# A mixture-of-experts layer: the gate weighting of expert outputs moves from GpSimd to VectorE

## Chip, cores and metric

The kernel runs on one core of a Trainium2 chip. The metric is the device time of one execution in microseconds, smaller is better. TensorE (PE) multiplies matrices into PSUM, ScalarE (ACT), VectorE (DVE) and GpSimd (POOL) work elementwise, and GpSimd also issues the indirect DMAs that gather and scatter rows by index. SyncE (SP) issues the plain loads. The engines run their own instruction queues in order and wait for one another by semaphores.

## What is computed

A cross-attention block with a residual, followed by a mixture of 16 experts of which each token uses two. Only the expert part matters here:

```
h = gelu(einsum('ecd,edf->ecf', packed, w1) + b1[:, None, :])
expert_out = einsum('ecf,efd->ecd', h, w2) + b2[:, None, :]
eflat = expert_out.reshape(E * capacity, d)
gathered = eflat[clip(slot, 0, E * capacity - 1)]
w = (gates.reshape(-1) * kept)[:, None]
out = (gathered * w).reshape(tokens, k, d).sum(axis=1)
x = x + tanh(g_ffn[0]) * out
```

E = 16, d = 512, the hidden size is 2048, capacity = 640 rows per expert. All is float32, and a product is made of three products of split operands (high and low parts).

## The kernel before

The attention phase runs over 8 groups of 512 tokens and writes x to `out`, its normalised rows to `xn_dram` and, per expert slot, a table entry of token number and gate (already times tanh of g_ffn). The change does not touch that phase.

The expert phase is a loop over the 16 experts on every engine. An expert's 640 slots are ST = 5 tiles of 128 rows, its hidden size 16 units u of 128 columns. How many rows TensorE works on is chosen per expert from the number of taken slots, in steps of 64 rows: 4, 5, 6, 7, 8 or 10 (`ARMS`). So experts differ in length.

- SyncE's queue: `load_weights` brings w1 and w2 for one pair of units, four pairs ahead (L519), after the buffer was split. The bias row b2 of the expert, broadcast to 128 partitions in `b2_sb`, is loaded behind pair 4 (L534), in the last expert behind all weights (L541).
- ScalarE's queue: it rounds the weights to their high parts (w1_high, w2_high), applies GELU from PSUM twice for h_f and h_h (L790, L791) and turns the next expert's rows (`rows_hi`).
- VectorE's queue: for each unit w2_low, hidden_lo and w1_low make the low parts (L1472, L1487, L1466). Behind the last unit come take_b1, one w2_low, five `rows_lo` for the next expert (L1478), then five times `add_bias`: it waits for TensorE's last product of tile i and writes `y_sb = psum + b2_sb` (L1497). A last w2_low follows, and then the next expert's `hidden_lo(e, 0)`. This one is two operations: the first 512 columns, which release TensorE's first down product (`down_first`, semaphore first_split), and the other 256.
- TensorE's queue: `up` and `down` for each unit, one behind the other. At an expert's start it is up(0), up(1), down_first; the latter writes y's banks 0 to 4 anew, and the order of VectorE's queue guarantees that add_bias has read them.
- GpSimd's queue: at an expert's start it copies the table `tab_next` to `tab_cur` (L629, semaphore tab_taken), loads the next table and gathers the next expert's rows (L619). Then, for each tile, it waits for y_biased, multiplies the rows by the gate, a scalar per partition (`y_w = y_sb * tab_cur[:, i, 1]`, L639), waits for its own result and issues the indirect DMA that adds the rows of `y_w` to `out` (L642). When all five have landed it releases `y_free` and begins the next expert.

Of the kernel before, what the change touches and what calls it, by code (L numbers as in the profile page):

```python
# [17 lines left out]
F32 = mybir.dt.float32  # L18
# [3 lines left out]
ALU = mybir.AluOpType  # L22
# [3 lines left out]
P = 128  # L26
# [172 lines left out]
def build(nc, x, ctxT, gx, gf, wqT, bq, wkT, bk, wvT, bv, woT, bo, rwT, rb, w1, b1, w2, b2, out):  # L199
# [4 lines left out]
    with ctx:  # L204
        def sem(name):
            return ctx.enter_context(nc.semaphore(name))
# [13 lines left out]
        with ExitStack() as one:  # L220
            def sb(name, shape, dt=F32):
                return one.enter_context(nc.sbuf_tensor(name, shape, dt))
# [74 lines left out]
        with ExitStack() as two:  # L297
            def sb(name, shape, dt=F32):
                return two.enter_context(nc.sbuf_tensor(name, shape, dt))

            raw1 = sb("raw_w1", [P, NRAW, UPL * D])
            raw2 = sb("raw_w2", [P, NRAW, UPL * D])
            w1_h = sb("w1_h", [P, UPL, DC, P], F32R)
            w1_l = sb("w1_l", [P, UPL, DC, P], F32R)
            w2_h = sb("w2_h", [P, UPL, D], F32R)
            w2_l = sb("w2_l", [P, UPL, D], F32R)
            xg = sb("xg", [P, ST, D])
            xT_h = sb("xT_h", [P, DC, CAP], F32R)
            xT_l = sb("xT_l", [P, DC, CAP], F32R)
            h_f = sb("h_f", [P, UPL, ROW])  # L310
            h_h = sb("h_h", [P, UPL, ROW], F32R)
            h_l = sb("h_l", [P, UPL, ROW], F32R)
            y_sb = sb("y_sb", [P, ST, D])
            y_w = sb("y_w", [P, ST, D])
            spare = sb("spare", [P, 1])
            b2_sb = sb("b2_sb", [P, D])
            b1_cur = sb("b1_cur", [P, FU])
            tab_next = sb("tab_next", [P, ST, 2], I32)
            tab_cur = sb("tab_cur", [P, ST, 2], I32)
# [61 lines left out]
        first_split = sem("first_split")  # L381
        even_down = sem("even_down")
        odd_rows = sem("odd_rows")
        y_biased = sem("y_biased")
        y_free = sem("y_free")
        y_weighted = sem("y_weighted")
        b2_loaded = sem("b2_loaded")
# [61 lines left out]
        def _(sp):  # L449
# [80 lines left out]
            with sp.Fori(0, E - 1) as e:  # L530
                for pair in range(PAIRS):
                    ahead = pair + NRAW
                    load_weights(e + ahead // PAIRS, ahead % PAIRS, e * FU + UPL * (pair + 1))
                    if pair == NRAW:  # L534

                        sp.dma_start(b2_sb[:], b2[bass.ds(e, 1), :].broadcast_to([P, D])).then_inc(b2_loaded, 16)
            for pair in range(PAIRS - NRAW):
                load_weights(E - 1, pair + NRAW, (E - 1) * FU + UPL * (pair + 1))

            load_weights(E - 1, 0, (E - 1) * FU + UPL * (PAIRS - NRAW + 1))  # L540
            sp.dma_start(b2_sb[:], b2[E - 1:E, :].broadcast_to([P, D])).then_inc(b2_loaded, 16)  # L541


        @block.gpsimd
        def _(pool):
# [82 lines left out]
            with pool.Fori(0, E) as e:  # L628
                pool.tensor_copy(tab_cur[:], tab_next[:]).then_inc(tab_taken, 1)  # L629
                pool.wait_ge(tab_taken, e + 1)  # L630
                for i in range(ST):
                    pool.wait_ge(gathered[i], 16 * e + 16)
                load_table(e + 1)
                pool.wait_ge(xg_turned, ST * (e + 1))
                gather(e + 1)

                for i in range(ST):
                    wait_apart(pool, y_biased, e * ST + i + 1)
                    pool.tensor_scalar(y_w[:, i, :], y_sb[:, i, :], tab_cur[:, i, 1:2].bitcast(F32), None,  # L639
                                       ALU.mult).then_inc(y_weighted, 1)  # L640
                    wait_apart(pool, y_weighted, e * ST + i + 1)
                    pool.indirect_dma_start(  # L642
                        out=out[:, :], out_offset=bass.IndirectOffsetOnAxis(ap=tab_cur[:, i, 0:1], axis=0),
                        in_=y_w[:, i, :], in_offset=None, compute_op=ALU.add).then_inc(added, 16)
                pool.wait_ge(added, (e + 1) * (16 * ST))
                pool.sem_inc(y_free, 1)
# [475 lines left out]
        def _(dve):  # L1122
# [369 lines left out]
                dve.wait_ge(h_gelu, e * FU + (UPL + u + 1))  # L1492
                low(slice(NARROW if u == 0 else 0, ROW)).then_inc(h_split, 1)

            def add_bias(e, i):
                dve.wait_ge(odd_rows, e * (PAIRS * ST) + (PAIRS - 1) * ST + i + 1)
                dve.tensor_tensor(y_sb[:, i, :], psum[:, i, :], b2_sb[:], ALU.add).then_inc(y_biased, 1)  # L1497

            dve.sem_inc(w1_split, UPL)
            dve.sem_inc(w2_split, UPL)  # L1500
# [8 lines left out]
            with dve.Fori(0, E) as e:  # L1509
                for u in range(UPL):  # L1510
                    hidden_lo(e, u)
                    w1_low(u + UPL, e)
                for u in range(UPL, FU):
                    w2_low(u, e)
                    hidden_lo(e, u)
                    w1_low(u + UPL, e)
                take_b1(e + 1)
                w2_low(FU, e)
                for i in range(ST):
                    rows_lo(e + 1, i)  # L1520
                dve.wait_ge(b2_loaded, 16 * e + 16)
                dve.wait_ge(y_free, e + 1)
                for i in range(ST):
                    add_bias(e, i)
                w2_low(FU + 1, e)


# [43 lines left out]
```

## Time and profile before

| | us |
| --- | --- |
| median of 3 runs | 2003.94 |
| lowest and highest | 2002.36, 2005.83 |
| the profiled execution | 2001.98 |
| its span in the trace | 2000.2 |
| TensorE busy | 1860.4 |
| ScalarE busy | 1128.9 |
| VectorE busy | 1075.5 |
| GpSimd busy | 628.9 |

The span runs from the first to the last event in the trace, and the execution's own time is 1.8 us more. Busy time says how much of the span an engine works, not whether anyone waits for it. For that the trace has the waits (who stood still until whose result), the chain that ended last, and the instructions of a stretch in order of time. Times in those are microseconds from the span's start; behind an instruction, in brackets, stands how long its engine idled before it and what ended that.

### The profile page before, as it was taken

How to read it: one execution, taken by the hardware profiler on the slowest of the kernel's cores; microseconds unless marked ns; L12 is line 12 of the kernel's file. 1: busy time of each engine (PE TensorE's matmuls, PEld its weight loads, DVE VectorE, ACT ScalarE, POOL GpSimd, SP SyncE). 2: the span in 40 equal slices, each digit the busy share in tenths (PEclk: the TensorE clock that was granted, in tenths of full speed). 3: DMA queues.
4: the chain of work that ended last, by engine and by line, in shares of the span. 5: the costliest groups of instructions: out<-in, count | busy, mean ns of one | idle time of the engine just before them, and what ended most of it. 6: DMA issues, size and time to landing. Idle time of an engine off the chain costs nothing.

```text
span 2000.2 us, 30343 instructions
## 1 busy us (share of the span) xinstructions
PE 1860.4 (93%) x9780; PEld 1563.7 (78%) x9781; DVE 1075.5 (54%) x2151; ACT 1128.9 (56%) x2422; POOL 628.9 (31%) x430
## 2 busy tenths in 40 slices
PE   6899999996399999999999999999999999999994
PEld 4677777773297889889988988888888888998893
DVE  6578888866255443563365355554545455337432
ACT  3777777773165544674475457665555555448442
POOL 0333555553403040323053123422314041305403
PEclk8999999998599999999999999999999999999997
DMA  6022221112434351454254326535435353326512
GB/s 226 22 85 85 78 81 63 62 53 94 129 132 128 125 130 70 116 174 115 89 164 130 115 75 193 154 103 152 122 125 130 116 145 108 109 89 188 153 47 26
DMA packets 83988, 225.01 MB, mean 112 GB/s; under 512 B 12578, under 2 KB 13218, under 8 KB 83955
## 3 DMA queue, kind: packets, MB, share of 16 engines
q1 hardware_dynamic: 63042, 181.18, 25.8%
q0 software_dynamic: 20912, 43.42, 11.2%
q8 instruction: 17, 0.28, 0.1%
q14 instruction: 17, 0.13, 0.0%
HBM read 184.04 MB, written 40.52 MB: 112 GB/s over the span
## 4 chain that ended last, share of the span: by engine, by line
PE 80%; DVE 9%; issue 5%; ACT 4%; POOL 2%; DMA 1%; DVEq 0%; POOLq 0%; SPq 0%; ACTq 0%
PE banks L831 14%; PE banks L833 13%; PE banks L832 13%; PE banks L1039 11%; PE banks L1040 11%; PE banks L1041 11%; ACT prob L678 2%; PE banks L1010 2%; PE banks L893 1%; PE banks L905 1%; DVE y_sb L1497 1%; DVE stats L1158 1%; DVE x L1242 1%; DMA slot_table<-entry,dest 1%; POOL slot_table L573 1%
## 5 line engine op out<-in xcount | busy, mean ns | idle before, releaser
L1487 DVE TENSOR_TENSOR h_l<-h_f,h_h 128x768 fp32r<-128x768 f32 (+2 forms) x272 | 253.6, 936 | 656.3 <-ACT h_h L791 655.9
L790 ACT ACTIVATE h_f<-banks,b_cur 128x768 f32<-128x768 f32 (+2 forms) x272 | 235.5, 866 | 467.1 <-PE banks L833 467.0
L831 PE MATMUL banks<-xT_h,w_h 128*128 128x384 f32 (+4 forms) x1344 | 445.2, 331 | 7.2 <-issue 5.9
L639 POOL TENSOR_SCALAR y_w<-y_sb,tab_cur 128x512 f32<-128x512 f32 x80 | 183.7, 2297 | 842.0 <-DVE y_sb L1497 842.0
L833 PE MATMUL banks<-xT_h,w_l 128*128 128x384 f32 (+4 forms) x1344 | 444.1, 330 | 0.0
L832 PE MATMUL banks<-xT_l,w_h 128*128 128x384 f32 (+4 forms) x1344 | 443.4, 330 | 0.0
L1039 PE MATMUL banks<-w_h,h_h 128*128 128x512 f32 (+1 forms) x1008 | 400.7, 397 | 6.6 <-DVE h_l L1487 6.2
L1040 PE MATMUL banks<-w_l,h_h 128*128 128x512 f32 (+1 forms) x1008 | 394.6, 392 | 0.0
L1041 PE MATMUL banks<-w_h,h_l 128*128 128x512 f32 (+1 forms) x1008 | 393.2, 390 | 0.0
L831 PEld LDWEIGHTS banks<-xT_h,w_h 128*128 128x128 f32 x1344 | 254.8, 190 | 33.4 <-issue 6.8
L832 PEld LDWEIGHTS banks<-xT_l,w_h 128*128 128x128 f32 x1344 | 254.9, 190 | 17.2
L833 PEld LDWEIGHTS banks<-xT_h,w_l 128*128 128x128 f32 x1344 | 254.8, 190 | 10.6
L780 ACT ACTIVATE w_h<-raw_w 128x512 fp32r<-128x512 f32 x258 | 162.9, 632 | 142.4 <-PE banks L1041 140.8
L791 ACT ACTIVATE h_h<-banks,b_cur 128x768 fp32r<-128x768 f32 (+2 forms) x272 | 233.2, 857 | 0.0
L1041 PEld LDWEIGHTS banks<-w_h,h_l 128*128 128x128 f32 (+1 forms) x1008 | 184.4, 183 | 46.8
L1472 DVE TENSOR_TENSOR w_l<-raw_w,w_h 128x512 fp32r<-128x512 f32 x258 | 183.2, 710 | 67.7 <-ACT w_h L780 59.8
L1039 PEld LDWEIGHTS banks<-w_h,h_h 128*128 128x128 f32 (+1 forms) x1008 | 184.7, 183 | 42.9 <-DVE h_l L1487 8.7
L1040 PEld LDWEIGHTS banks<-w_l,h_h 128*128 128x128 f32 (+1 forms) x1008 | 184.8, 183 | 35.7
L678 ACT ACTIVATE prob<-banks,nmax 128x128 f32<-128x128 f32 x512 | 180.3, 381 | 44.3 <-DVE nmax L1221 43.9
L579 POOL TENSOR_TENSOR prob<-prob,rinv 128x1024 f32<-128x1024 f32 x64 | 121.4, 1897 | 257.7 <-DVE rinv L1229 257.7
L1466 DVE TENSOR_TENSOR w_l<-raw_w,w_h 128x512 fp32r<-128x512 f32 x258 | 185.0, 717 | 0.6 <-ACT w_h L768 0.2
L768 ACT ACTIVATE w_h<-raw_w 128x512 fp32r<-128x512 f32 x258 | 162.7, 631 | 11.4 <-DVEq L1460 11.4
(153 smaller groups left out, 2319.4 us busy)
## 6 DMA issues: line engine op xcount, KB each, us to landing
raw_w<-in_w SPq DMA_DIRECT2D x258, 512.0 KB, 4.1
out_rows<-x SPq DMA_DIRECT2D x37, 256.0 KB, 3.1
x_sb<-in_x SPq DMA_DIRECT2D x8, 1024.0 KB, 6.3
xr<-in_x SPq DMA_DIRECT2D x8, 1024.0 KB, 8.2
xn_rows<-xn SPq DMA_DIRECT2D x32, 256.0 KB, 2.1
b_sb<-in_b SPq DMA_DIRECT2D x16, 256.0 KB, 4.5
xg<-xn_rows,tab_next POOLq DMA_INDIRECT x85, 4.3
xn_rows<-x SPq DMA_DIRECT2D x5, 256.0 KB
```

Source lines behind the costliest of these rows:

```text
L639: pool.tensor_scalar(y_w[:, i, :], y_sb[:, i, :], tab_cur[:, i, 1:2].bitcast(F32), None, ALU.mult).then_inc(y_weighted, 1)
L678: ins = act.activation(prob[:, j % 2, h, :], psum[:, 2 * (j % 2) + bank, (h % HQ) * KEYS:(h % HQ + 1) * KEYS], ACT.Exp, bias=nmax[:, j % 2 ...
L790: act.activation(h_f[:, u % 2, cols], h_filling(u)[:, cols], ACT.Gelu, bias=bias)
L791: return act.activation(h_h[:, u % 2, cols], h_filling(u)[:, cols], ACT.Gelu, bias=bias)
L831: pe.matmul(dst, ah, bh, start=(i == 0), stop=False)
L832: pe.matmul(dst, ah, bl, start=False, stop=False)
L833: ins = pe.matmul(dst, al, bh, start=False, stop=(i == n - 1))
L1039: pe.matmul(y, hh, wh, start=first, stop=False, skip_group_check=not first)
L1040: pe.matmul(y, hh, wl, start=False, stop=False, skip_group_check=not first)
L1041: ins = pe.matmul(y, hl, wh, start=False, stop=True, skip_group_check=not first)
L1466: dve.tensor_tensor(w1_l[:, n], raw1[:, r, n * D:(n + 1) * D].rearrange("p (c n) -> p c n", c=DC), f32(w1_h[:, n]), ALU.subtract).then_inc ...
L1487: return dve.tensor_tensor(h_l[:, u % 2, cols], h_f[:, u % 2, cols], f32(h_h[:, u % 2, cols]), ALU.subtract)
```

## The change

```diff
-            y_sb = sb("y_sb", [P, ST, D])
+            b2_w = sb("b2_w", [P, ST, D])
...
     load_weights(e + ahead // PAIRS, ahead % PAIRS, e * FU + UPL * (pair + 1))
-    if pair == NRAW:
+    if pair == 0:
         sp.dma_start(b2_sb[:], b2[bass.ds(e, 1), :].broadcast_to([P, D])).then_inc(b2_loaded, 16)
...
 for i in range(ST):
-    wait_apart(pool, y_biased, e * ST + i + 1)
-    pool.tensor_scalar(y_w[:, i, :], y_sb[:, i, :], tab_cur[:, i, 1:2].bitcast(F32), None,
-                       ALU.mult).then_inc(y_weighted, 1)
     wait_apart(pool, y_weighted, e * ST + i + 1)
     pool.indirect_dma_start(
...
-            def add_bias(e, i):
+            def weigh_bias(e, i):
+                if i == 0:
+                    dve.wait_ge(b2_loaded, 16 * e + 16)
+                    dve.wait_ge(tab_taken, e + 1)
+                dve.tensor_scalar(b2_w[:, i, :], b2_sb[:], tab_cur[:, i, 1:2].bitcast(F32), None, ALU.mult)\
+                    .then_inc(bias_weighted, 1)
+
+            def weigh_rows(e, i):
                 dve.wait_ge(odd_rows, e * (PAIRS * ST) + (PAIRS - 1) * ST + i + 1)
-                dve.tensor_tensor(y_sb[:, i, :], psum[:, i, :], b2_sb[:], ALU.add).then_inc(y_biased, 1)
+                dve.scalar_tensor_tensor(out=y_w[:, i, :], in0=psum[:, i, :], scalar=tab_cur[:, i, 1:2].bitcast(F32),
+                                         in1=b2_w[:, i, :], op0=ALU.mult, op1=ALU.add).then_inc(y_weighted, 1)
...
     w1_low(u + UPL, e)
+    if 0 <= u - FU // 2 < ST:
+        weigh_bias(e, u - FU // 2)
...
-                dve.wait_ge(b2_loaded, 16 * e + 16)
+                dve.wait_ge(bias_weighted, ST * e + ST)
                 dve.wait_ge(y_free, e + 1)
                 for i in range(ST):
-                    add_bias(e, i)
+                    weigh_rows(e, i)
```

So (y + b2) * gate becomes y * gate + b2 * gate. The second product, `b2_w`, depends on the table and the bias row alone and is made for one tile in each of the units 8 to 12. In the last expert the bias row is loaded behind its first pair of weights.

GpSimd, end of an expert, before: two of the five tiles, with the wait for the last addition.

```order
L639 TENSOR_SCALAR y_w<-y_sb,tab_cur 128x512 [waits y_biased]
L642 DMA out_rows<-y_w,tab_cur 4736x512 [waits y_weighted]
L395 REGISTER_ALU
L639 TENSOR_SCALAR y_w<-y_sb,tab_cur 128x512 [waits y_biased]
L642 DMA out_rows<-y_w,tab_cur 4736x512 [waits y_weighted]
L645 REGISTER_ALU
L628 REGISTER_ALU [waits added]
```

And after, the same stretch (`wait_apart` is the register line):

```order
L640 DMA out_rows<-y_w,tab_cur 4736x512 [waits y_weighted]
L395 REGISTER_ALU
L640 DMA out_rows<-y_w,tab_cur 4736x512 [waits y_weighted]
L643 REGISTER_ALU
L629 REGISTER_ALU [waits added]
```

GpSimd's queue has the adding DMAs alone there, each behind VectorE's result.

VectorE in the middle of an expert, units 8 and 9, after (before, the rows of L1497 are not there; `b_w` is b2_w):

```order
L1485 TENSOR_TENSOR h_l<-h_f,h_h 128x768 [waits h_gelu]
L1464 TENSOR_TENSOR w_l<-raw_w,w_h 128x512 [waits w1_hi]
L1495 REGISTER_ALU
L1497 TENSOR_SCALAR b_w<-b_sb,tab_cur 128x512 [waits tab_taken,b2_loaded]
L1470 TENSOR_TENSOR w_l<-raw_w,w_h 128x512 [waits w2_hi]
L1490 REGISTER_ALU
L1485 TENSOR_TENSOR h_l<-h_f,h_h 128x768 [waits h_gelu]
L1464 TENSOR_TENSOR w_l<-raw_w,w_h 128x512 [waits w1_hi]
L1497 TENSOR_SCALAR b_w<-b_sb,tab_cur 128x512
```

One operation per unit stands between w1_low and the next w2_low, for five units.

VectorE at the end of an expert, the last rows_lo and the first tiles, before:

```order
L1478 TENSOR_TENSOR xT_l<-banks,xT_h 128x4x128 [waits xg_hi]
L1496 ISA [waits y_free,b2_loaded]
L1497 TENSOR_TENSOR y_sb<-banks,b_sb 128x512 [waits odd_rows]
L1496 REGISTER_ALU
L1497 TENSOR_TENSOR y_sb<-banks,b_sb 128x512 [waits odd_rows]
```

And after:

```order
L1476 TENSOR_TENSOR xT_l<-banks,xT_h 128x4x128 [waits xg_hi]
L1529 ISA
L1501 ISA [waits y_free,bias_weighted]
L1502 SCALAR_TENSOR_TENSOR y_w<-banks,tab_cur,b_w 128x512 [waits odd_rows]
L1501 REGISTER_ALU
L1502 SCALAR_TENSOR_TENSOR y_w<-banks,tab_cur,b_w 128x512 [waits odd_rows]
```

The five operations keep their place and their wait for TensorE; their form is another.

## Rows read from the trace of the kernel before

**Rows 1.** The page's first part: busy time, share and instructions of each engine.
```profile
PE 1860.4 (93%) x9780; PEld 1563.7 (78%) x9781; DVE 1075.5 (54%) x2151; ACT 1128.9 (56%) x2422; POOL 628.9 (31%) x430
```

**Rows 2.** Waits over the whole span: engine, line, releaser: total us, times, longest.
```profile
POOL y_w L639 <- DVE y_sb L1497: 842.0, 16, 81.1
...
PE banks L1039 <- DVE h_l L1487: 6.2, 4, 2.1
```

**Rows 3.** The chain that ended last, its end: start us, us, what.
```profile
1972.77 0.69 DVE y_sb L1497
1973.67 1.58 POOL y_w L639
...
1977.97 1.64 POOL y_w L639
...
1980.44 1.60 POOL out_rows L642
...
1992.50 1.59 POOL out_rows L642
```

**Rows 4.** DMA from 1960 to 2001 us (queue: packets, MB, engines' share); L642's landing times.
```profile
q0 software_dynamic: 720, 1.31, 25.4%
...
out_rows<-y_w,tab_cur POOLq DMA_INDIRECT x5, 5.0
...
DMA to landing us min/median/max: 4.5/5.3/7.9
```

**Rows 5.** Timeline of VectorE and GpSimd near 516 us: start, us, engine, line.
```profile
515.91 0.17 DVE L1335 TENSOR_SCALAR trash_f<-trash_f 128x8 f32<-128x8 f32 x1
...
516.89 0.96 POOL L573 DMA_INDIRECT slot_table<-entry,dest  x1 [8.19 <-DVE trash_f L1335]
518.15 0.96 POOL L573 DMA_INDIRECT slot_table<-entry,dest  x1 [0.30 <-issue]
```

**Rows 6.** VectorE's groups by line and form: count, busy us, mean ns, idle before.
```profile
L1497 DVE TENSOR_TENSOR y_sb<-banks,b_sb 128x512 f32<-128x512 f32 x80 | 49.2, 681 | 0.0
...
L1242 DVE SCALAR_TENSOR_TENSOR x<-banks,tanh_gx,xr 128x512 f32<-128x512 f32 x32 | 23.9, 748 | 21.1 <-PE banks L833 21.0
...
L1345 DVE TENSOR_SCALAR v_cur<-v_all 128x512 f32 x5 | 2.0, 410 | 0.0
...
L1436 DVE TENSOR_SCALAR bo_sb<-bo_sb,tanh_gx 128x512 f32<-128x512 f32 x1 | 0.5, 489 | 1.1 <-ACT tanh_gf L750 1.1
```

**Rows 7.** Timeline at three borders between experts: VectorE, GpSimd and TensorE.
```profile
825.54 3.07 DVE L1497 TENSOR_TENSOR y_sb<-banks,b_sb 128x512 f32<-128x512 f32 x5
828.53 0.68 DVE L1472 TENSOR_TENSOR w_l<-raw_w,w_h 128x512 fp32r<-128x512 f32 x1
829.13 1.02 DVE L1487 TENSOR_TENSOR h_l<-h_f,h_h 128x512 fp32r<-128x512 f32 x2
830.06 1.39 DVE L1466 TENSOR_TENSOR w_l<-raw_w,w_h 128x512 fp32r<-128x512 f32 x1
...
828.88 1.86 POOL L642 DMA_INDIRECT out_rows<-y_w,tab_cur  x1 [0.87 <-DVE y_sb L1497]
...
829.87 0.50 PE L1039 MATMUL banks<-w_h,h_h 128*128 128x512 f32 x1 [1.40 <-DVE h_l L1487]
...
1255.45 0.37 PE L833 MATMUL banks<-xT_h,w_l 128*128 128x448 f32 x1
1255.87 0.50 PE L1039 MATMUL banks<-w_h,h_h 128*128 128x512 f32 x1
...
1514.71 1.06 DVE L1487 TENSOR_TENSOR h_l<-h_f,h_h 128x512 fp32r<-128x512 f32 x2
...
1515.84 0.39 PE L1039 MATMUL banks<-w_h,h_h 128*128 128x512 f32 x1
```

**Rows 8.** Timeline in the expert of 256 rows: VectorE at unit 8, GpSimd's table copy.
```profile
1832.03 0.96 DVE L1487 TENSOR_TENSOR h_l<-h_f,h_h 128x768 fp32r<-128x768 f32 x1 [0.80 <-ACT h_h L791]
...
1832.61 0.43 POOL L629 COPY tab_cur<-tab_next 128x10 int32<-128x10 int32 x1 [4.08 <-DMA out_rows<-y_w,tab_cur]
```

More of the change, by code:

```diff
@@ L383, in build @@
         odd_rows = sem("odd_rows")
-        y_biased = sem("y_biased")
+        bias_weighted = sem("bias_weighted")
         y_free = sem("y_free")
@@ L538, in _ @@
                 load_weights(E - 1, pair + NRAW, (E - 1) * FU + UPL * (pair + 1))
+                if pair == 0:
+                    sp.dma_start(b2_sb[:], b2[E - 1:E, :].broadcast_to([P, D])).then_inc(b2_loaded, 16)
             load_weights(E - 1, 0, (E - 1) * FU + UPL * (PAIRS - NRAW + 1))
-            sp.dma_start(b2_sb[:], b2[E - 1:E, :].broadcast_to([P, D])).then_inc(b2_loaded, 16)
         @block.gpsimd
```

## The prediction

> **What bounds the kernel now.** I read the engines' busy shares first: TensorE is busy for 93% of the span, GpSimd for 31% [rows 1]. GpSimd's busy time is therefore no argument by itself. Next I read who waited for whom. GpSimd's weighing (L639) found its input late by 842 us in 16 waits, one per expert: it idles until VectorE's bias addition arrives. TensorE waited for VectorE's first hidden rows (h_l) in four places, 6.2 us together [rows 2]. So in the middle of the experts GpSimd is hidden, and two places are left to look at: the end of the last expert, where nothing runs beside GpSimd, and the border between experts, where VectorE's queue can be late for TensorE.
>
> The end is read in the chain that ended last [rows 3]. From 1973.67 to 1994.09 us it is GpSimd alone: weigh, short gap, issue the adding transfer, weigh again. From the second issue (1980.44) to the fifth (1992.50) there are three periods of 4.02 us. One period is a weighing of 1.64, a gap of about 0.80 and an issue of 1.59. After the fifth issue begins its transfer takes 5.0 us to land [rows 4], that is until 1997.5; 2.7 us of closing work follow up to 2000.2. The profiled execution took 2001.98 us as a whole.
>
> **The end, after the change.** The weighing leaves GpSimd, so the first issue waits for VectorE's first weigh_rows and the others come behind one another.
> First issue: VectorE began its first addition at 1972.77 [rows 3]. With the fused operation at 748 ns [rows 6] the tile is there at 1973.52. From a finished VectorE entry (515.91 plus 0.17) to the first table scatter that waits for it (516.89) were 0.81 us [rows 5], so the first issue starts at 1974.33.
> Later issues: transfers that are issued without work between them start after a gap of 0.30 us [rows 5]. An adding issue itself takes 1.59 to 1.60 [rows 3], the first of a group 1.86 [rows 7]. The fifth then starts at 1974.33 + 1.86 + 0.30 + 3 x 1.89 = 1982.16, 10.3 us before 1992.50. VectorE needs 3.1 us for five additions today [rows 7] and some 3.4 for five fused operations, so it is never late.
> Transfers: today each has the DMA engines to itself. In the last 41 us the software queue used 25.4% of them [rows 4], 10.4 us for five tiles or 2.08 each. Back to back they could become the bound, since 2.08 is more than 1.89. First data after the first issue's end at 1976.19, last one 4 x 2.08 later at 1984.51, against 1994.09 today: 9.6 us.
> The two bounds lie close together and I take **10.0 us** saved. If the 0.80 us gap that now stands before an adding issue belongs to that kind of issue and not to the weighing before it, the fifth starts at 1974.33 + 1.86 + 0.80 + 3 x 2.39 = 1984.16, 8.3 us saved. I take 0.30, because the table scatters too wait for a semaphore and have it.
>
> **The border between experts.** weigh_rows replaces add_bias in the same place of VectorE's queue, five per expert. The addition from PSUM takes 681 ns; the nearest fused operation, also 128x512 with PSUM, SBUF and a per-partition scalar, takes 748 [rows 6]. Five of them add 5 x 0.067 = 0.34 us ahead of the first hidden rows of the next expert.
> The Trainium skill, page "VectorE: DVE Perf Modes", section on the TRN2 errata, gives 120 + 512 cycles at 0.96 GHz for any PSUM-source operation of this size, which is an estimate of 658 ns for both forms; by that the border would cost nothing and the time would be 1993.9. The rows have 681 and 748, and the measurement decides.
> Who waits: at 829.87 TensorE starts the down product 1.40 us late, directly behind h_l, which VectorE began at 829.13 without a pause after w_l, itself directly behind the five additions [rows 7]. There the 0.34 us go to the end in full. I found this in three experts of five steps of 64 rows (825, 1005, 1185 us) and one of four (1803). In two experts of seven steps (1251 and 1336 us) the down product starts 0.42 us after the matmul before it, where the steps are 0.20: already late, so in full as well [rows 7]. An h_l of this size takes 0.69 like the w_l ahead of it (two inputs, 128x512): from 829.13 to 829.82, and 0.05 us later TensorE starts. In the three experts of 512 rows the down product starts at 1515.84, and h_l's first half, begun at 1514.71, is there at 1514.71 + 0.69 + 0.05 = 1515.45, 0.39 us early [rows 7]. That just hides 0.34. The larger experts have more room. Sum: 6 x 0.34 = **2.0 us** lost; between 0 (no difference in form) and 3 if the three of 512 rows lose theirs too.
>
> **The mid-expert work.** weigh_bias is one scalar multiplication SBUF to SBUF per tile, at u = 8 to 12. The rows bound it by 410 ns (scalar written in the instruction) and 489 (scalar from memory) [rows 6]; I take 489, 2.4 us per expert. It stands between w1_low(u + 2) and w2_low(u + 1). The tightest expert is the one of 256 rows before 1858 us: its VectorE pauses 0.80 us per unit before h_l, waiting for ScalarE [rows 8]. The operation fits in, w2_low moves by up to 0.49 inside that pause, h_l does not move. Cost nothing; without that cover it would be 5 x 0.49 per expert. Its wait for tab_taken holds VectorE only if GpSimd copies the table late. In that same expert the copy started at 1832.61, just when VectorE was at h_l(8), begun at 1832.03 [rows 8]; today that would be tight, but the copy stands behind the five scatters and moves forward by some 8 us with them. The bias row's load moves from behind pair 4 to behind pair 0 of SyncE's queue; half an expert lies between it and its reader, some 24 us even in the shortest (1803.6 to 1858.2), and the weight loads behind it are four pairs ahead of need. Zero.
>
> **The sum.** -10.0 + 2.0 = -8.0 us. Against the profiled execution: 2001.98 to 1994.0. That execution was 2 us under the median of the runs, which is 2003.94, so I forecast **1995.9** for the median.
>
> **Rivals.**
> 1. The gap of 0.80 stays: 8.3 saved, 2.0 lost, 1997.6. For it: every adding issue of today has it. Against: each of these follows a weighing.
> 2. Adding transfers disturb each other. Over the whole run their landing took 4.5 to 7.9 us [rows 4]; if the last one needs 7.9 in place of 5.0, 7.1 are saved and 2.0 lost: 1998.8.
> 3. Relief reaches TensorE. Beside y_w a w_l operation took 1.39 us in place of 0.69 [rows 7]; without y_w such stretches end. But the four waits of TensorE, 6.2 us in all, hang on h_l operations that were not stretched, so I see nothing beyond about 2 us: 1993.9. The Trainium skill, page "SBUF — State Buffer", section "Who interferes with whom", says that VectorE's second port is shared with GpSimd under an exclusive lock, and that an operation with two SBUF inputs meets it. The trace agrees with the doubled w_l, and by the rule these stretches go altogether.
> 4. It doesn't shorten the end: an adding issue waits until the transfer before it has landed, as today nothing shows two of them in flight in this loop. Five at 5.0 us: the fifth starts at 1974.33 + 20.0 = 1994.3, 1.8 later than now; with the border +3.8, 2007.7. Against: table scatters go out every 1.26 us [rows 5].
> 5. Slower: the scatters now begin while weigh_rows 3 to 5 run, and if an issue held these up as y_w held w_l, by 0.70 each, a border would grow by 2.1 + 0.34 = 2.44 us. Six borders in full and three less 0.39: 20.8 us, less 10.0: 2014.7. It decides from a growth of 1.24 us per border. Against: at 829.13 h_l ran beside an adding issue (from 828.88) at its plain length [rows 7], and the 80 bias additions, five per expert with y_w beside some, all took about 681 ns.
>
> **Chances and range.** Forecast 0.61, rival 1 0.13, rival 2 0.08, rival 3 0.06, rival 4 0.04, rival 5 0.04, 0.04 for what I don't name (split between same and slower). A measurement of this kernel tells some 0.2%, 4 us, from no change. Faster by more: the forecast and rivals 1 to 3, 0.88. Same: rival 4 and half of the rest, 0.07. Slower: 0.05. The range takes in the bounds of the end (8.3 to 10.3, or 7.1), of the border (0 to 3) and some 1.5 us for the median itself: 1992.5 to 1999.5.
>
> **What would show it.** GpSimd has no weighing left, and its five last issues start within 8 us of one another (1.89 to 2.1 apart; 2.4 is rival 1, 5 is rival 4). The last issue starts 10 us nearer to TensorE's end. VectorE's fused operation has about 748 ns, the bias weighing 410 to 489. TensorE's waits for h_l go from 6.2 to some 7.6 us, in the same four places, and VectorE's pauses in mid-expert shrink by the new operation. I am wrong if these waits grow by over a microsecond each, if TensorE gets new waits in mid-expert, or if the last transfer lands over 6 us after its issue.

## The result and the profile after

| | before | after |
| --- | --- | --- |
| median of 6 runs each, us | 2004.26 | 1996.10 |
| lowest and highest | 2002.36, 2005.83 | 1992.81, 1998.14 |
| ratio, with its 95% interval | | 0.9958 (0.9945 to 0.9971) |
| profiled execution, us | 2001.98 | 1995.18 |

The change saves 8.2 us of 2004. First the page of the changed kernel: busy time, share and instructions of each engine, and one queue's packets, MB and share of the DMA engines.

```profile
PE 1857.8 (93%) x9780; PEld 1561.3 (78%) x9781; DVE 1090.5 (55%) x2231; ACT 1128.7 (57%) x2422; POOL 478.9 (24%) x350
...
q0 software_dynamic: 20912, 43.42, 10.4%
```

Against [rows 1], GpSimd has lost its 80 multiplications and 150 us of busy time; VectorE has gained 80 operations and 15 us. That 150 us bought 8 us says again that GpSimd was hidden nearly everywhere. What counts is the end and the borders.

**The end.** The timeline of GpSimd from 1977 us on (start, us, engine, line, operation, in brackets its idle time before and what ended it), under it VectorE's row there:

```profile
1977.00 1.64 POOL L640 DMA_INDIRECT out_rows<-y_w,tab_cur  x1 [84.27 <-DVE y_w L1502]
1978.94 1.88 POOL L640 DMA_INDIRECT out_rows<-y_w,tab_cur  x1 [0.30 <-DVE y_w L1502]
1981.13 1.55 POOL L640 DMA_INDIRECT out_rows<-y_w,tab_cur  x1 [0.30 <-issue]
1982.99 1.55 POOL L640 DMA_INDIRECT out_rows<-y_w,tab_cur  x1 [0.30 <-issue]
1984.85 1.55 POOL L640 DMA_INDIRECT out_rows<-y_w,tab_cur  x1 [0.30 <-issue]
```

```profile
1975.40 3.38 DVE L1502 SCALAR_TENSOR_TENSOR y_w<-banks,tab_cur,b_w 128x512 f32<-128x512 f32 x5
```

Measured from VectorE's first operation on the finished tiles, the fifth issue started 19.73 us later before (1972.77 to 1992.50, [rows 3]) and 9.45 later now (1975.40 to 1984.85): 10.28 sooner. From the fifth issue's start to the end of the span it was 7.70 us (to 2000.2), and is 8.55 now (to 1993.4). So the tail went from 27.43 to 18.00 us, 9.4 less. The stretch behind the last issue grew because that transfer landed later: 5.6 us after its issue, 4.8 before. For the five of the tail together the trace of after has (before: 4.8/5.0/5.1)

```profile
DMA to landing us min/median/max: 4.7/5.3/5.6
```

**The borders.** The groups of VectorE by line and form (count, busy us, mean ns, idle before):

```profile
L1502 DVE SCALAR_TENSOR_TENSOR y_w<-banks,tab_cur,b_w 128x512 f32<-128x512 f32 x80 | 54.0, 742 | 0.0
L1497 DVE TENSOR_SCALAR b_w<-b_sb,tab_cur 128x512 f32<-128x512 f32 x80 | 38.8, 485 | 0.0
```

and TensorE's first down product at three borders, in its timeline (320, 448 and 256 rows):

```profile
832.41 0.51 PE L1037 MATMUL banks<-w_h,h_h 128*128 128x512 f32 x1 [1.70 <-DVE h_l L1485]
...
1259.37 0.50 PE L1037 MATMUL banks<-w_h,h_h 128*128 128x512 f32 x1 [0.34 <-DVE h_l L1485]
...
1812.15 0.50 PE L1037 MATMUL banks<-w_h,h_h 128*128 128x512 f32 x1 [2.35 <-DVE h_l L1485]
```

The fused operation takes 742 ns against the addition's 681 [rows 6]: five of them, 0.31 us. The waits grew by just that: 1.40 to 1.70 at the three borders into experts of 320 rows, 2.05 to 2.35 at the one of 256, and at the two of 448 rows the step from the start of the matmul before to the down product's went from 0.42 us to 0.71. At the three of 512 rows this step stayed at 0.23. That is 6 x 0.30 = 1.8 us, all at the places named.

A third row tells what the waits' sums don't. For one expert after another I compared the stretch from one border to the next, and they differ by these 0.3 us and by at most 0.15 otherwise, but for one: the expert of 256 rows took 53.30 us after and 54.60 before, 1.3 less although its border's wait is 0.30 longer. The granted clock tells why. Stretches of that border before (window, its length, PE busy and count, PEld, DVE, ACT, POOL, then the clock, the DMA share, GB/s):

```profile
1808.00:1809.00 1.00, 1.00 (x3) 0.84 (x4) 1.00 (x2) 1.00 (x2) 1.00 (x2) 0.60 0.36 74
1809.00:1810.00 1.00, 1.00 (x4) 0.73 (x3) 1.00 (x2) 0.67 (x2) 1.00 (x1) 0.50 1.01 360
1810.00:1811.00 1.00, 1.00 (x6) 0.90 (x5) 1.00 (x2) 0.41 (x1) 1.00 (x1) 0.50 0.91 283
1811.00:1812.00 1.00, 1.00 (x8) 1.00 (x8) 0.96 (x2) 0.22 (x1) 0.69 (x1) 0.69 1.02 344
```

and after:

```profile
1812.00:1813.00 1.00, 0.85 (x4) 0.70 (x5) 1.00 (x3) 1.00 (x3) 1.00 (x1) 1.00 0.91 156
1813.00:1814.00 1.00, 1.00 (x7) 0.87 (x6) 0.88 (x2) 0.78 (x3) 1.00 (x1) 1.00 0.70 115
```

In the execution of before TensorE came out of its wait of 2.05 us at 0.50, the 1.2 GHz level, and did only 3 to 6 matmuls a microsecond; in the one of after it came out of a wait of 2.35 at 1.00, with 7. The prediction had no term for this.

**Mid-expert.** The end of an expert's scatters now lies nearer its start. GpSimd's waits for the landing (62.6 us in all before), and the landing times of L640's transfers over the whole run:

```profile
POOL tab_cur L630 <- DMA out_rows<-y_w,tab_cur: 106.6, 15, 8.1
```

```profile
DMA to landing us min/median/max: 4.7/8.1/10.4
```

In the expert of 256 rows the table copy starts at 1828.44, 20.9 us after the first weigh_rows (1807.52); before it was 29.0 after the first add_bias (1832.61 against 1803.56). So it is 8.1 us sooner, and the first weigh_bias, at 1836.30, finds the table ready. Its timeline shows what such operations do to VectorE there:

```profile
1836.30 0.62 DVE L1497 TENSOR_SCALAR b_w<-b_sb,tab_cur 128x512 f32<-128x512 f32 x1
1836.84 0.67 DVE L1470 TENSOR_TENSOR w_l<-raw_w,w_h 128x512 fp32r<-128x512 f32 x1
1837.65 0.96 DVE L1485 TENSOR_TENSOR h_l<-h_f,h_h 128x768 fp32r<-128x768 f32 x1
...
1840.75 0.96 DVE L1485 TENSOR_TENSOR h_l<-h_f,h_h 128x768 fp32r<-128x768 f32 x1 [0.54 <-ACT h_h L789]
```

The pause of 0.80 before h_l [rows 8] is 0.54 at one unit and gone at another. TensorE has no wait of 0.1 us or more for h_l in the units with a weigh_bias. The cover is thinner, but it holds.

### The profile page after: what moved, and what is told of

Same layout as the page of the kernel before. It is cut to its first block, busy times and chain, and to the rows that moved or that the text cites. A ratio compares the mean times of both kernels' runs of the same rounds, so it can differ in the third digit from the quotient of the medians.

```text
span 1993.4 us, 30295 instructions
## 1 busy us (share of the span) xinstructions
PE 1857.8 (93%) x9780; PEld 1561.3 (78%) x9781; DVE 1090.5 (55%) x2231; ACT 1128.7 (57%) x2422; POOL 478.9 (24%) x350
## 4 chain that ended last, share of the span: by engine, by line
PE 80%; DVE 9%; issue 5%; ACT 4%; DMA 1%; POOL 1%; DVEq 0%; SPq 0%; POOLq 0%; ACTq 0%
PE banks L829 14%; PE banks L831 13%; PE banks L830 13%; PE banks L1037 11%; PE banks L1038 11%; PE banks L1039 11%; ACT prob L676 2%; PE banks L1008 2%; PE banks L891 1%; PE banks L903 1%; DVE y_w L1502 1%; DVE stats L1156 1%; DMA slot_table<-entry,dest 1%; DVE x L1240 1%; POOL slot_table L574 1%
## 5 line engine op out<-in xcount | busy, mean ns | idle before, releaser
L1485 DVE TENSOR_TENSOR h_l<-h_f,h_h 128x768 fp32r<-128x768 f32 (+2 forms) x272 | 247.1, 911 | 650.9 <-ACT h_h L789 650.0
L640 POOL DMA_INDIRECT out_rows<-y_w,tab_cur x80 | 144.2, 1803 | 994.8 <-DVE y_w L1502 980.1
L1470 DVE TENSOR_TENSOR w_l<-raw_w,w_h 128x512 fp32r<-128x512 f32 x258 | 177.7, 689 | 58.3 <-ACT w_h L778 53.2
L1464 DVE TENSOR_TENSOR w_l<-raw_w,w_h 128x512 fp32r<-128x512 f32 x258 | 176.8, 685 | 0.9 <-ACT w_h L766 0.2
```

The lines of the kernel that those rows point to most:

```text
L1464: dve.tensor_tensor(w1_l[:, n], raw1[:, r, n * D:(n + 1) * D].rearrange("p (c n) -> p c n", c=DC), f32(w1_h[:, n]), ALU.subtract).then_inc ...
L1470: dve.tensor_tensor(w2_l[:, n], raw2[:, r, n * D:(n + 1) * D], f32(w2_h[:, n]), ALU.subtract).then_inc(w2_split, 1)
L1485: return dve.tensor_tensor(h_l[:, u % 2, cols], h_f[:, u % 2, cols], f32(h_h[:, u % 2, cols]), ALU.subtract)
```

## The experiments

All runs below have before's runs on their own chip beside them. Two numbers from each trace help where medians scatter. **Head** is the time from the span's start to the first down product at the third border (829.87 us before [rows 7], 832.41 after): the attention phase, the table and the first three experts. **Rest** is from there to the span's end (2000.2 - 829.87 = 1170.3 before, 1993.4 - 832.41 = 1161.0 after). It holds the thirteen experts left, with twelve borders, and the tail.

### GpSimd keeps a multiplication of the same length

```diff
 wait_apart(pool, y_weighted, e * ST + i + 1)
+pool.tensor_scalar(dead[:, i, :], y_w[:, i, :], tab_cur[:, i, 1:2].bitcast(F32), None,
+                   ALU.mult).then_inc(dead_done, 1)
+wait_apart(pool, dead_done, e * ST + i + 1)
 pool.indirect_dma_start(
```

> The changed kernel, but GpSimd again multiplies each 128x512 tile by the gate before it issues the tile's adding transfer; the product goes to a buffer that nobody reads. VectorE is as in the changed kernel. My theory (the gain is GpSimd's work between the last issues): the five last issues stand 4.0 us apart again, the last one starts some 20 us after VectorE's first weigh_rows in place of 9.45, and the time is 9 to 11 us above the changed kernel's 1996.1, at 2005 to 2007, a little above the kernel before because the fused operation's 0.3 us per border stays. Rival (the gain comes from VectorE or from the earlier bias, and GpSimd's work was hidden): the time stays within 2 us of 1996.1. In the 256-row expert the matmuls after the border show whether the clock falls with GpSimd's work or not: if contention had cost TensorE time there, it is back; if it is the clock, either can be.

Measured: 2007.34 us, ratio 1.0026 (1.0015 to 1.0037), 11.2 above the changed kernel's median and just over the expected range. The last issues, in GpSimd's timeline:

```profile
1991.71 1.59 POOL L645 DMA_INDIRECT out_rows<-y_w,tab_cur  x1 [0.81 <-POOL dead L642]
1992.80 2.13 POOL L642 TENSOR_SCALAR dead<-y_w,tab_cur 128x512 f32<-128x512 f32 x1
1995.73 1.59 POOL L645 DMA_INDIRECT out_rows<-y_w,tab_cur  x1 [0.80 <-POOL dead L642]
```

The period is 4.02 us again, as in [rows 3], and the tail 27.5. The gap of 0.80 stands behind a multiplication only, never between two bare issues. So the whole gain at the end comes from taking the multiplication out of GpSimd's row, and none of it from VectorE's fused operation. This run also tests the relief from contention (the prediction's third rival). VectorE's w_l operations, 685 and 689 ns in the changed kernel, go back to means of 707 to 716 ns here. TensorE's waits for h_l at the borders are the changed kernel's (1.70 at 830.62), and every stretch from border to border behind the second border is too, except the one of the expert of 256 rows. That one is 2.2 us longer. Its clock fell, which costs 1.5 (below), and it has two new waits for h_l, in mid-expert (8.1 us in 6 waits became 8.8 in 8):

```profile
1817.89 0.47 PE L1042 MATMUL banks<-w_h,h_h 128*128 128x512 f32 x1 [0.18 <-DVE h_l L1490]
...
1824.19 0.47 PE L1042 MATMUL banks<-w_h,h_h 128*128 128x512 f32 x1 [0.43 <-DVE h_l L1490]
```

The h_l operations before them ran beside a multiplication of GpSimd's and took 1.09 and 1.33 us in place of 0.96. So slower VectorE operations in mid-expert cost nothing in the longer experts, and 0.6 us in the shortest. The kernel before, whose GpSimd multiplied too, has no such wait in its profile. The profiled execution is 9.8 us over the changed kernel's: 9.5 in the tail, 2.2 in this expert, less 1.8 of the head.

### A plain addition in place of the fused operation

```diff
-dve.scalar_tensor_tensor(out=y_w[:, i, :], in0=psum[:, i, :], scalar=tab_cur[:, i, 1:2].bitcast(F32),
-                         in1=b2_w[:, i, :], op0=ALU.mult, op1=ALU.add).then_inc(y_weighted, 1)
+dve.tensor_tensor(y_w[:, i, :], psum[:, i, :], b2_w[:, i, :], ALU.add).then_inc(y_weighted, 1)
```

> The changed kernel with a plain addition (psum + b2_w) in place of the fused weigh_rows; the gate on the expert's own rows is left out. My theory (the fused form's extra 60 ns, five times, lies on the path at six borders): the operation takes 681 ns in place of 742, TensorE's waits for the first hidden rows go back from 1.70 to 1.40 us in the three experts of 320 rows and from 2.35 to 2.05 in the one of 256, the two of 448 rows lose their 0.3, and the time falls by 1.8 us to some 1994.3. Rival (the border is set by something else, such as ScalarE's GELU): waits and time stay, 1996.1.

Measured: 1993.35 us, ratio 0.9955 (0.9941 to 0.9969). The form and the wait:

```profile
L1502 DVE TENSOR_TENSOR y_w<-banks,b_w 128x512 f32<-128x512 f32 x80 | 49.2, 681 | 0.0
```

```profile
PE banks L1037 <- DVE h_l L1485: 6.2, 4, 2.0
```

Both are those of before, and the four waits are 1.39, 1.40, 1.40 and 2.05 again. The stretches into the six short experts are each 0.30 shorter than the changed kernel's. So the whole loss at the borders is the form's extra 61 ns. The median can't show 1.8 us; the rest of the span (1158.9 against 1161.0) does.

### The five weigh_bias directly before weigh_rows

```diff
-                    if 0 <= u - FU // 2 < ST:
-                        weigh_bias(e, u - FU // 2)
...
                 for i in range(ST):
                     rows_lo(e + 1, i)
+                for i in range(ST):
+                    weigh_bias(e, i)
```

> The changed kernel with the five weigh_bias operations directly ahead of the five weigh_rows in place of units 8 to 12. My theory (mid-expert they are covered by VectorE's pauses, at the border they are not): each adds 0.40 us to the border, 2.0 together. At the six borders where TensorE already waits all of it counts (12 us), at the three of 512 rows about 1.9 (6 us), at the end 2.0, at the borders with more room less: 2016 to 2022. TensorE's waits at the 320-row borders become 3.7 us. Rival (their place does not matter, or mid-expert they cost as much): 1996 to 1998.

Measured: 2026.43 us, ratio 1.0123 (1.0106 to 1.0139), above the expected range.

```profile
PE banks L1037 <- DVE h_l L1485: 27.2, 9, 4.6
```

Nine waits in place of six: 3.90 at the borders of 320 rows, 4.55 at the one of 256, 2.5 at those of 448 and 1.96 at those of 512, which had none. From the second border to the last the experts took 1295.8 us, against 1265.7 in the changed kernel. Of these 30 us the waits are 19.1 (27.2 less 8.1). Most of the rest is the clock, at the four borders with the longest waits and at one of 512 rows. Behind the 3.90 us wait at 834.72 the trace has

```profile
836.00:838.00 2.00, 2.00 (x6) 1.30 (x6) 1.07 (x2) 0.00 (x0) 1.90 (x1) 0.52 0.93 237
838.00:839.00 1.00, 1.00 (x8) 0.85 (x7) 0.00 (x0) 0.43 (x1) 0.79 (x1) 1.00 0.95 252
```

and the experts of 320 rows became 3.7 us longer with 2.2 us more of waiting, the one of 256 rows 4.75 longer. Of the three borders of 512 rows, with the same wait of 1.96 us in one execution, the clock fell behind the first alone, and the expert there became 3.8 us longer, the other two 2.2:

```profile
1448.50:1452.00 3.50, 3.46 (x9) 2.74 (x10) 2.39 (x4) 0.33 (x1) 2.92 (x2) 0.56 0.84 230
1541.70:1545.00 3.30, 3.29 (x14) 2.72 (x15) 2.36 (x4) 0.50 (x2) 2.89 (x2) 1.00 0.80 193
```

The expectation had counted the waits and not the clock. The place in the middle is thus worth some 30 us to this change: it is what makes the product of bias and gate free.

### Scatters without the addition

```diff
-                        in_=y_w[:, i, :], in_offset=None, compute_op=ALU.add).then_inc(added, 16)
+                        in_=y_w[:, i, :], in_offset=None).then_inc(added, 16)
```

> The changed kernel with the scatters writing their rows in place of adding them to out; the addition is left out. My theory (the end is set by the adding issue, 1.55 to 1.88 us each, and by the adding transfer): an issue takes 0.95 us as the gathers' does, the five start 1.26 us apart, the last one 6.6 us after VectorE's first weigh_rows in place of 9.45, and the transfers land sooner: 3 to 4 us less, 1992 to 1993. Rival (an issue of this shape costs the same without the addition): 1996.1, the issues 1.85 apart.

Measured: 1990.11 us, ratio 0.9939 (0.9924 to 0.9954).

```profile
1976.88 1.01 POOL L640 DMA_INDIRECT out_rows<-y_w,tab_cur  x1 [92.34 <-DVE y_w L1502]
...
1982.04 0.97 POOL L640 DMA_INDIRECT out_rows<-y_w,tab_cur  x1 [0.30 <-issue]
```

An issue takes 0.97 us in place of 1.55, so the fifth starts 6.8 us behind the first weigh_rows in place of 9.45, and the span ends 6.4 us later in place of 8.55. The tail is 13.1 us, 4.9 less. The issues came as expected; it was more in all because the end came 2.2 us sooner, where the expectation had left about 1 us for it. In the changed kernel the tail hangs on GpSimd's row of issues and on what follows the last of them.

### What a border waits for: shortening VectorE's row

TensorE's wait at a border is the length of a row of VectorE's operations: five weigh_rows, one w2_low, then the first h_l. In four kernels I took operations out of that row. Moving the conversion:

```diff
                 for i in range(ST):
                     weigh_rows(e, i)
-                w2_low(FU + 1, e)
...
+                    w2_low(1, e)
```

where the added line stands in hidden_lo(e, 0), between the half that releases TensorE and the other half; the first expert's conversion, ahead of the loop, moves to that place too.

> The changed kernel, but the second of the two w2 conversions that stood between the last weigh_rows of an expert and the first hidden operation of the next is put behind that first hidden operation. Theory (VectorE's row of operations at a border is what TensorE waits for): the hidden operation comes 0.5 to 0.6 us sooner at each border, so the waits fall from 1.70 to 1.10 (three 320-row experts), from 2.35 to 1.75 (256 rows) and from about 0.3 to nothing (two of 448 rows): 3 x 0.6 + 0.6 + 2 x 0.3 = 3.0 us below the changed kernel, about 1993, ratio to the kernel before 0.994. Rival (the first hidden operation is held by ScalarE's function or the matmuls of the up step, not by the conversions): waits as in the changed kernel, 1996, ratio 0.996. Second rival (the later place of the conversion makes the second half of w2's use wait): a new wait of TensorE inside the first units, over 1998.

Pulling two weigh_rows ahead, into VectorE's pauses between the copies:

```diff
-                for i in range(ST):
+                for i in range(3):
                     rows_lo(e + 1, i)
...
-                for i in range(ST):
+                weigh_rows(e, 0)
+                rows_lo(e + 1, 3)
+                weigh_rows(e, 1)
+                rows_lo(e + 1, 4)
+                for i in range(2, ST):
                     weigh_rows(e, i)
```

> The changed kernel, with two of an expert's five weigh_rows pulled ahead of the last two row transposes' copies of the next expert (order: copies 0, 1, 2, weigh 0, copy 3, weigh 1, copy 4, weigh 2 to 4). Theory (the tail is paced by GpSimd's row of adding issues, which starts with the first weigh_rows; borders by VectorE's row): the first addition is issued some 3 us sooner against the end of TensorE's work where copies stood between, so the tail shrinks by up to 3.1 us if copies are still made in the last expert, by nothing if the last expert has none; borders into short experts lose up to 1.1 us of waiting where a weigh_rows fits into a pause, and give back 0.66 us for each where the copies are then late. Net between 0 and 6 us below the changed kernel, 1990 to 1996. Rival (the copies are what TensorE's transposes wait for): new waits of TensorE for the copied rows at the ends of the experts with 320 and 256 rows, 0.7 us for each of four to five experts, 1996 to 2000.

The conversion moved and one weigh_rows ahead of the last copy:

> Both of the last two edits in part: the w2 conversion later, and one weigh_rows ahead of the last copy. Theory (VectorE's row at the border): each operation of about 0.6 us that leaves the row takes the wait down by itself until it is gone: waits 1.70 to about 0.65, 2.35 to about 1.3, 448 rows to nothing: 3 x 1.05 + 1.05 + 2 x 0.3 = 4.8 us, with up to 1.1 in the tail: 1990 to 1992, ratio 0.993 to 0.994. Rival (the copies are late instead): no more than the kernel with the conversion alone moved gives.

And the changed kernel beside them:

> The changed kernel itself, beside the three others on one chip. Theory: 0.9958 of the kernel before again (0.9945 to 0.9971), TensorE's waits for the hidden operation 1.70 three times and 2.35 once, the fifth adding issue 9.4 us after the first weigh_rows has begun. In the expert of 256 rows the first matmuls behind the wait of 2.35 run either at the full clock (the expert then takes 53.3 us) or at half of it for some 3.5 us (55.5 us): if the two go with the wait alone, 53.3 as before; if they differ from execution to execution at the same wait, either may come.

In a second group of runs, on one chip again, came the two edits whole, and two repetitions:

> The w2 conversion behind the first hidden operation, and two weigh_rows ahead of the last two copies: both of the separate edits whole. Theory (one row of VectorE's operations at the border sets TensorE's wait; the two edits each take one operation of 0.6 to 0.65 us out of it): TensorE's waits for the hidden operation, 0.61 three times and 1.26 once with either of the two best orders so far, fall by 0.6 each, to about 0 and 0.66, so 2.4 us less in the expert phase than those, with the tail of the order with two early ones: 1982 to 1983.5, ratio 0.989 to 0.990. Rival (ScalarE's conversion of the hidden tile comes next, less than 0.6 us behind): waits stay at 0.3 to 0.6 and the time near 1984.5.

> The kernel with the w2 conversion moved, once more. Its runs were 6.5 us below the changed kernel's, of which its borders in the trace hold some 3.3; the other part lay before the first expert. If that part is scatter of one execution, the second border (the first weigh_rows of the second expert) comes this time anywhere from 704 to 711 us and the median moves toward 1991.5; if it belongs to the edit (which also takes one conversion out of the code ahead of the loop), the border stays near 704 and the median near 1988.4.

> The changed kernel once more, beside the run above on the same chip. Its second border was at 709.7 and 708.2 us in two profiles; scatter would put it anywhere from 704 to 711, a property of the kernel near 709 again. The wait of 2.35 us at the border into the expert of 256 rows stays; behind it the clock either stays at full speed (the stretch from that border's first down matmul to the next border's is then 56.0 us) or falls to half for some 3.5 us (57.5).

Measured (wait: TensorE's, at a border into 320 and into 256 rows; all times in us):

| kernel | median | ratio to before (95%) | waits | head | rest |
| --- | --- | --- | --- | --- | --- |
| changed, again | 1994.93 | 0.9960 (0.9946 to 0.9974) | 1.70, 2.35 | 832.5 | 1162.6 |
| changed, third | 1996.51 | 0.9965 (0.9953 to 0.9977) | 1.70, 2.35 | 832.4 | 1162.2 |
| conversion later | 1988.41 | 0.9926 (0.9913 to 0.9940) | 1.10, 1.75 | 827.7 | 1158.8 |
| the same again | 1992.20 | 0.9943 (0.9928 to 0.9958) | 1.10, 1.76 | 832.9 | 1159.1 |
| two weigh_rows early | 1984.65 | 0.9908 (0.9894 to 0.9922) | 0.61, 1.26 | 828.5 | 1153.6 |
| conversion later, one early | 1985.38 | 0.9912 (0.9899 to 0.9926) | 0.61, 1.26 | 828.4 | 1155.0 |
| conversion later, two early | 1986.86 | 0.9915 (0.9902 to 0.9929) | 0.61, 1.26 | 832.1 | 1153.7 |

The waits came as expected, to the hundredth, where one conversion leaves the row: each wait is 0.60 shorter, and the waits at 448 rows are gone. The median came out 6.5 us below the changed kernel's, twice the 3.0 expected. The repetition settles that: it kept the waits and the rest (1159.1), but its head was back at 832.9 and its median 4.3 below the changed kernel's of that group. So the other 3 us were the head's, and this scatters between executions of one kernel by 5 us.

Two early weigh_rows came out below the range that was expected (1984.65 against 1990 to 1996), as did the next kernel (1985.38 against 1990 to 1992). Part of that is the head, which was near 828 in both profiles, 4 us under the changed kernel's beside them; 1.1 of it is the shorter wait at the third border. Behind the head the gain is large too: the waits of 320 rows fell by 1.1, no new wait came at the copies, and the rest is 8.8 us shorter than 1162.4. Some 4.2 of that are the waits (1.1 at three borders, and 0.3 and 0.65 in the stretches that end at the two of 448 rows), 3.2 lie behind the last border's down product, in the tail, and 1.1 are in the expert of 256 rows (56.3 us from its border to the next, against 57.5), where the clock did not fall behind the wait of 1.26:

```profile
1803.70:1807.00 3.30, 3.14 (x19) 2.70 (x19) 2.28 (x5) 3.26 (x7) 2.69 (x3) 1.00 0.84 186
```

In the tail VectorE's row now reads

```profile
1964.22 0.74 DVE L1502 SCALAR_TENSOR_TENSOR y_w<-banks,tab_cur,b_w 128x512 f32<-128x512 f32 x1
1965.62 0.69 DVE L1476 TENSOR_TENSOR xT_l<-banks,xT_h 128x512 fp32r<-128x512 f32 x1 [0.65 <-ACT xT_h L782]
1966.22 0.74 DVE L1502 SCALAR_TENSOR_TENSOR y_w<-banks,tab_cur,b_w 128x512 f32<-128x512 f32 x1
```

with the first issue at 1965.82, before the last copy. The copies are made in the last expert too, though nobody needs them.

The two edits together should have ended the waits of 320 rows and brought 1982 to 1983.5 us. They did not (1986.86), and the rival had it right. VectorE's row at the second such border:

```profile
1007.96 2.06 DVE L1503 SCALAR_TENSOR_TENSOR y_w<-banks,tab_cur,b_w 128x512 f32<-128x512 f32 x3
1010.62 0.69 DVE L1485 TENSOR_TENSOR h_l<-h_f,h_h 128x512 fp32r<-128x512 f32 x1 [0.60 <-ACT h_h L789]
```

VectorE now stands still for 0.60 us until ScalarE's h_h is there, and TensorE's wait stays 0.61. In the two kernels with fewer operations moved, h_l followed VectorE's row with no such pause, and the wait was 0.61 too: there VectorE's row and ScalarE's h_h were ready at about the same time. From there on the bound is ScalarE's, and a shorter row of VectorE's gives nothing more. The three best kernels are not told apart by their medians (1984.65, 1985.38, 1986.86, whose intervals overlap). By their rests the two with two early weigh_rows are 1.3 us ahead of the one with one.

The repetitions bear on the clock too. With the same wait of 2.35 us before the expert of 256 rows, the clock stayed at 1.00 in the first profile of the changed kernel (above) and fell in both later ones. The third one's stretches:

```profile
1812.00:1813.00 1.00, 0.95 (x2) 0.79 (x3) 0.93 (x2) 1.00 (x3) 1.00 (x1) 0.56 0.93 162
1813.00:1814.00 1.00, 1.00 (x4) 0.79 (x3) 0.96 (x2) 0.53 (x2) 1.00 (x1) 0.50 0.67 105
1814.00:1815.00 1.00, 1.00 (x5) 0.81 (x4) 0.60 (x1) 0.04 (x1) 0.69 (x2) 0.50 0.75 254
```

From that border's down product to the next border's it was 55.99 us where the clock stayed and 57.46 in both where it fell. This is also the difference between the rests of 1161.0, 1162.6 and 1162.2: the first profile of after had luck worth some 1.5 us. Against 1162.4 before's 1170.3, whose clock fell too, is 7.9 us more.

## Why the prediction was right, and where its sizes were off

The forecast was 1995.9 us, the median 1996.1. Step by step:

- **The end: 10.0 predicted, 9.4 measured, a size off.** The start of the fifth issue was worked out to 9.39 us after the first weigh_rows and was 9.45. Its parts erred both ways: the first issue took 1.64 us and the second 1.88, where 1.86 and 1.59 were assumed, and the later ones 1.55. What was mis-sized is the stretch behind the last issue, taken as unchanged: 8.55 us in place of 7.70. With a multiplication between the issues it was 7.47, with plain scatters 6.36, and in the other kernels with adding issues back to back 8.4 to 8.7. So five adding transfers closely behind one another do cost some 0.85 us at the end, and 0.8 of it is the landing of the last one, 5.6 us behind its issue in place of 4.8. This is the prediction's second rival, in kind, at three tenths of its price. The landings were 2.5 to 1.9 us apart, so the prediction's other bound for the end, transfers 2.08 apart and 9.6 us saved, was the nearer of its two.
- **The gap (rival 1)** fell: 0.30 between all five issues, and 0.80 only behind a multiplication, which the first experiment brought back.
- **The border: 2.0 predicted, 1.8 measured**, in the six places named and in none of the three of 512 rows. The four waits grew from 6.2 to 7.45 us, where 7.6 was forecast, and the trace lists 8.1 because the two of 448 rows now count as waits. The operation took 742 ns, not 748. The Trainium skill's page "VectorE: DVE Perf Modes", section on the TRN2 errata, would have both forms take the same; the run with a plain addition, at 681 ns and 0.30 us less per border, decides for the rows.
- **Mid-expert: 0 predicted, and no wait of TensorE appeared** in the units with a weigh_bias; there is one of 0.11 us at 1818.2, ahead of them. weigh_bias took 485 ns. The run that put it at the border shows what that cover was worth: 30 us.
- **Relief (rival 3)** fell as a gain in time, though it happened as an event: w_l's mean went from 717 to 685 ns (L1466 before, L1464 now). The Trainium skill's page "SBUF — State Buffer", section "Who interferes with whom", agrees in the doubled operations [rows 7] and in their return with the multiplication; between before and after it led to no time that a trace shows, since none of the relieved operations stood in a row that TensorE waited for. With the multiplication put back it did: 0.18 and 0.43 us in the shortest expert, where two h_l operations were stretched.
- **Serial issues, and scatters that stretch weigh_rows (rivals 4 and 5)** fell: issues 1.86 us apart, and five weigh_rows in 3.4 us beside them.
- **The chances** of same and slower are given as 0.07 and 0.05, where their parts make 0.06 each (0.04 for the rival, 0.02 for half of the rest). Nothing hangs on it.
- **The clock had no step in the prediction**, and it should have had a doubt. The working was made against one profiled execution, in which it had fallen. Between the two profiled executions lie 6.8 us: 9.4 for the tail, less 1.8 for the borders, plus 1.6 for the clock in the expert of 256 rows (1.3 and the 0.3 of its longer wait), less 2.4 because the second border came at 709.68 us, not at 707.30. The last two are not the change's; without them it is 7.6 us.

That forecast and median lie 0.2 us apart is in part luck. The terms of the change itself come to 7.6 us and not to 8.0, and the medians' differences scatter: 8.2, 8.7 and 6.1 us in the three groups of runs that hold the changed kernel.

What stays open: what decides whether the clock falls behind a wait of some 2 us, why the expert of 256 rows is still 0.3 us longer with the early weigh_rows than in the changed kernel with the clock up (56.3 against 56.0), and why the head comes at 828 or at 832. The head holds a wait of TensorE's for the first gathered rows (26.7 to 29.8 us over the profiles), which is not touched by any of these kernels, and no run took it apart.

## What to carry to other kernels

An engine with 31% of busy time and 842 us of idleness can still be worth 9 us where nothing runs beside it: read the tail as a row of its own, count what stands in it per tile, and ask for each operation whether another engine has a pause for it. At the places where an engine hands over at a border, count the row that it works off before the operation that is waited for; each 0.6 us taken out came back in full at four borders, until the next engine's result was the late one. Compare executions by stretches between landmarks, since 3 us of effect drown in 5 us of scatter ahead of them.

## What was not expected of the hardware

- TensorE's granted clock behind the same wait differs between executions. Before the expert of 256 rows it stayed at 1.00 behind 2.35 us in the changed kernel's first profile and in the one with plain scatters, and fell to 0.50 for some 3.5 us in the changed kernel's other two and in the one with the multiplication put back. Behind 2.05 it fell in the kernel before and stayed in the one with the plain addition. Behind 1.75 it fell in both profiles (57.5 us from border to border), behind 1.26 in none of three. Behind 1.96 it fell once and stayed twice within one execution. Each fall to 0.50 for some 3.5 us cost about 1.5 us.
- An adding indirect issue takes GpSimd 1.55 us where the same scatter without the addition takes 0.97. Over the whole run of the changed kernel it had a median of 1.63 and a longest of 3.42, at the borders, beside VectorE's operations with two inputs.
- Adding transfers issued closely behind one another land later, and how much depends on what runs beside them. In the tail, where they are alone and up to 2.2 us apart, the median is 5.3 us (longest 5.6) against 5.0 (5.1) for those 4 us apart. Over the whole run, with the weights' loads beside them, it is 8.1 us against 5.3 before and 5.2 with the multiplication put back.
- Two issues of one kind had a gap of 0.30 us, also where a semaphore of VectorE's, already set, was waited for between them; behind GpSimd's own arithmetic it was 0.80.
